# Layer norm in token rows instead of feature rows, in an eight-core layered attention kernel with hand-written engine orders

## The chip, the cores and the metric

One Trainium2 chip, 8 cores, each with its own batch row of 512 tokens and its own copy of all weights. The cores exchange nothing. The metric is the device time in microseconds of the slowest core. A core has TensorE (PE in the profile, PEld for its weight loads), VectorE (DVE), ScalarE (ACT), GpSimd (POOL) and SyncE (SP, which here only starts DMAs).

## The reference

`x` is 8 x 512 x 128, fp32. After a layer norm there are two branches: one causal attention (the gate attention), and six layers of windowed attention and feed-forward, whose result goes through SiLU and multiplies the first. Of a layer, what touches the change is the feed-forward half:

```python
def ffn_layer(x, g, bln, W1, b1, W2, b2):
    mu = x.mean(-1, keepdims=True)
    var = ((x - mu) ** 2).mean(-1, keepdims=True)
    xn = (x - mu) / jnp.sqrt(var + 1e-05) * g + bln
    a, gate = jnp.split(xn @ W1 + b1, 2, -1)
    return a * jax.nn.gelu(gate, approximate=False) @ W2 + b2
for i in range(6):
    x = attn_layer(shift_tokens(x), Wqkv[i], q_scale[i], k_scale[i], Wo[i]) + x
    x = ffn_layer(shift_tokens(x), ...) + x
```

## The kernel before

A core first runs the gate attention (until about 105 us), then the six layers. The layers are cut into 24 jobs: job n is layer n // 4 and token tile n % 4 (128 tokens). A job is a chain of kinds of work: `proj` 0 to 5 (PE: queries 0 and 1, keys 2 and 3, values 4 and 5, each 512 columns into one of two PSUM banks `pj`); for queries and keys ACT squares the bank (L427), DVE multiplies it by the rotary tables (L568) and later sums the squares (`squares`, L576), takes norms (`norms` 0 to 3, with a logarithm and an exponential on ACT between the first and the second, kind `seed`, L433 and L437); POOL adds (`add`, L325) and scales (`scale`, L333) the rotated halves; PE transposes them (`turn`, L760), ACT copies them out (L446); `score` (PE L774 and L781, DVE L605 and L609, ACT's exponential L451), `sum` (DVE L614 and L618, POOL L345), `turnp` (PE L792, ACT L457), `pv` (PE L810, ACT L462), `wo` (PE L819, DVE L625), then the layer norm, `up` (PE L845, ACT's GELU L479, DVE L642) and `down` (PE L853, DVE L652, which adds the residual and counts `x_ffn`).

Several jobs are in flight. Each engine works through one list in a fixed order: `plan(engine)` sorts the entries of `TIMES[engine]`, each at `PERIOD * n + at`, so only the order of these numbers matters, not their size. The list repeats with each job; in one turn of it PE does the projections of job n, the turns of job n-1 and n, the scores of job n-1, the attention output and the mean of job n-2, and the feed-forward of job n-3. The projections of job n wait for `x_ffn` of job n-4, the same tokens a layer earlier. ACT loads a table set twice in a job: the exponential's and the GELU's (L355).

The layer norm of a job before: features lie on partitions. PE centres (`mean`, L827: centring matrix as the weights, `xa` streamed), ACT squares the result (L467) and copies it to SBUF (L470); PE sums the squares over the partitions with a column of 1/128 (`var`, L832); DVE adds EPS (L598), POOL raises to the power -0.5 (L318), PE spreads the 128 values over all partitions (`wide`, L835), DVE multiplies (L631, `diag`) and applies gain and bias (L634, `xn`). Of POOL's other work, `tables` (L294) runs once a layer, and `tail` (L340) copies 32 columns of keys.

Of the kernel before, what the change touches and what calls it, by code (L numbers as in the profile page):

```python
# [7 lines left out]
CORES, S, D = 8, 512, 128  # L8
# [10 lines left out]
EPS = 1e-5  # L19
# [3 lines left out]
W2_AT, VEC_AT, SCALE_AT, WO_AT = 2 * FF, 2 * FF + 3 * D, 3 * INNER, 3 * INNER + 4 * DH  # L23
# [9 lines left out]
PERIOD = 18.48  # L33
TIMES = {
    "sync": [
        ("shift", 0, 25.36), ("proj", 0, 32.37), ("down", 0, 98.23), ("wo", 0, 113.29),
    ],
    "pool": [
        ("tables", 0, -91.08), ("add", 0, -75.90), ("add", 1, -68.77), ("scale", 0, -68.77), ("add", 2, -66.66),
        ("scale", 1, -66.17), ("scale", 2, -66.11), ("add", 3, -62.00), ("scale", 3, -58.67),  # L40
        ("tail", 0, -51.43), ("sum", 0, -45.30), ("sum", 1, -39.89), ("rstd", 0, -22.57),
    ],
    "act": [
        ("proj", 0, -26.04), ("proj", 1, -21.82), ("proj", 2, -16.16), ("proj", 3, -14.09), ("seed", 0, -9.67),
        ("proj", 4, -8.66), ("proj", 5, -7.70), ("turn", 0, -7.57), ("turn", 1, -1.52), ("turn", 2, 2.53),
        ("turn", 3, 5.90), ("score", 0, 9.73), ("score", 1, 10.88), ("turnp", 0, 12.14), ("pv", 0, 20.21),
        ("turnp", 1, 21.97), ("pv", 1, 23.96), ("mean", 0, 29.11), ("up", 0, 46.27),
    ],
    "dve": [
        ("proj", 0, -87.67), ("proj", 1, -87.22), ("squares", 0, -87.03), ("proj", 2, -85.69),  # L50
        ("squares", 1, -80.41), ("norms", 0, -80.17), ("proj", 3, -79.42), ("norms", 1, -78.19),
        ("norms", 2, -78.02), ("norms", 3, -76.88), ("score", 0, -58.22), ("sum", 0, -54.07),
        ("score", 1, -51.96), ("sum", 1, -51.53), ("wo", 0, -37.30), ("var", 0, -33.29), ("wide", 0, -25.42),
        ("up", 0, -19.03), ("down", 0, -16.43),
    ],
    "pe": [
        ("proj", 0, 34.32), ("proj", 1, 35.89), ("proj", 2, 39.29), ("proj", 3, 40.90), ("proj", 4, 46.82),
        ("proj", 5, 47.98), ("turn", 0, 50.22), ("turn", 1, 56.31), ("turn", 2, 58.20), ("turn", 3, 62.92),
        ("score", 0, 64.86), ("score", 1, 66.01), ("turnp", 0, 72.29), ("pv", 0, 75.78), ("turnp", 1, 77.34),
        ("pv", 1, 79.38), ("wo", 0, 83.54), ("mean", 0, 84.90), ("var", 0, 88.89), ("wide", 0, 95.95),  # L60
        ("up", 0, 100.98), ("down", 0, 102.82),
    ],
}

# [31 lines left out]
def build(nc, x_in, table_in, ident_in, mask_in, wqkv1_in, wo1_in, bo_in, wattn_dram, wffn_dram, out):  # L96
    fp32, bf16, i32 = mybir.dt.float32, mybir.dt.bfloat16, mybir.dt.int32
    ALU, ACT, AX = mybir.AluOpType, mybir.ActivationFunctionType, mybir.AxisListType

    with ExitStack() as ctx:  # L100
        def sb(name, shape, dt=fp32):
            return ctx.enter_context(nc.sbuf_tensor(name, shape, dt))
# [4 lines left out]
        def sem(name):  # L107
# [44 lines left out]
        pT = sb("pT", [128, 2, 4, 4, W])  # L152
        oT = sb("oT", [128, 2, PAIRS, 2, 2, W])

        xc = sb("xc", [128, 128])
        xc2 = sb("xc2", [128, 128])
        diag = sb("diag", [128, 128])
        xn = sb("xn", [128, 128])
        ffbuf = sb("ffbuf", [128, 2, 3, 128])
        gate, hid = ffbuf[:, 0, :, :], ffbuf[:, 1, :, :]  # L160
# [42 lines left out]
         o_ready, y_ready, x_attn) = (sem(name) for name in (  # L203
             "sc_ready mx_ready shifted_ready p_ready sum_ready ri_ready pn_ready tp_ready pt_ready pv_ready "
             "o_ready y_ready x_attn").split())
        (mean_ready, xc_ready, xc2_ready, var_ready, var_copied, rstd_ready, xn_step, wide_ready, xn_ready, up_ready,
         gate_ready, hid_ready, down_ready, x_ffn) = (sem(name) for name in (
             "mean_ready xc_ready xc2_ready var_ready var_copied rstd_ready xn_step wide_ready xn_ready up_ready "
             "gate_ready hid_ready down_ready x_ffn").split())
        edge_ready = sem("edge_ready")  # L210
        g_ready, gated, out_turned, res_ready = sem("g_ready"), sem("gated"), sem("out_turned"), sem("res_ready")
# [67 lines left out]
        def _(pool):  # L279
# [30 lines left out]
            for kind, n, i in plan("pool"):  # L310
                l, t = n // TT, n % TT
                if kind == "tables" and t == 0 and l:
                    layer_tables(l)
                elif kind == "rstd":

                    pool.wait_ge(var_copied, n + 1)
                    pool.wait_ge(wide_ready, n)
                    nc.gpsimd.tensor_tensor(rstd[:, :], var[:, :], half_neg[:, 0:1], ALU.pow).then_inc(rstd_ready, 1)  # L318
                elif kind == "add":

                    pool.wait_ge(prod_ready, 4 * n + i + 1)
                    part = slice(512 * (i % 2), 512 * (i % 2) + 512)
                    own = rot[:, i // 2, part].rearrange("p (h s d) -> p h s d", s=2, d=DH // 2)
                    other = rot_s[:, i // 2, part].rearrange("p (h s d) -> p h s d", s=2, d=DH // 2)[:, :, ::-1, :]
                    nc.gpsimd.tensor_tensor(own, own, other, ALU.add).then_inc(added, 1)  # L325
                elif kind == "scale":

                    qk, a = i // 2, i % 2
                    pool.wait_ge(rn_step, RN_STEPS * (n + 1))
                    pool.wait_ge(added, 4 * n + i + 1)  # L330
                    r3 = rot[:, qk, 512 * a:512 * a + 512].rearrange("p (h d) -> p h d", d=DH)
                    at = H * qk + H // 2 * a
                    nc.gpsimd.tensor_tensor(r3, r3, rn[:, n % 2, at:at + H // 2].unsqueeze(2).broadcast_to([128, H // 2, DH]),  # L333
                                            ALU.mult).then_inc(normed, 1)
                elif kind == "tail" and t:

                    pool.wait_ge(turn_out, 4 * n)

                    pool.wait_ge(sc_ready, past(UNITS * (n - TT + 1)))
                    nc.gpsimd.tensor_copy(kT[:, t, :, 0:W], kT[:, t - 1, :, 128:128 + W]).then_inc(tail_ready, 1)  # L340
                elif kind == "sum":
                    U = UNITS * n + i
                    pool.wait_ge(ri_ready, U + 1)
                    p3 = p[:, U % F_RING, :].rearrange("p (i k) -> p i k", i=8)
                    nc.gpsimd.tensor_tensor(p3, p3, rinv[:, U % F_RING, :].unsqueeze(2).broadcast_to([128, 8, 2 * W]),  # L345
                                            ALU.mult).then_inc(pn_ready, 1)

        @block.scalar
        def _(act):
# [63 lines left out]
            for kind, n, i in plan("act"):  # L413
# [49 lines left out]
                elif kind == "mean":  # L463
                    act.wait_ge(mean_ready, n + 1)

                    act.wait_ge(var_ready, n)
                    nc.scalar.activation(xc2[:, :], fb[:, 0, 0:128], ACT.Square).then_inc(xc2_ready, 1)  # L467

                    act.wait_ge(xn_ready, n)
                    nc.scalar.copy(xc[:, :], fb[:, 0, 0:128]).then_inc(xc_ready, 1)  # L470
                elif kind == "up":
                    tables(GELU)
                    act.wait_ge(wffn_in[l % 2], 16 * (l // 2 + 1))
# [16 lines left out]
        def _(dve):  # L490
# [9 lines left out]
            def chain(counter, start):  # L500

                steps = [start]

                def link(ins):
                    ins.then_inc(counter, 1)
                    steps[0] += 1
                    dve.wait_ge(counter, steps[0])
                return link
# [46 lines left out]
            for kind, n, i in plan("dve"):  # L555
# [37 lines left out]
                                                       op1=ALU.mult).then_inc(rn_step, 1)  # L593
                elif kind == "var":

                    dve.wait_ge(var_ready, n + 1)
                    dve.wait_ge(rstd_ready, n)
                    nc.vector.tensor_scalar(var[:, :], fb[:, 0, 128:129], EPS, None, ALU.add).then_inc(var_copied, 1)  # L598
                elif kind == "score":
                    U = UNITS * n + i  # L600
                    s4 = sc.rearrange("p b (i k) -> p b i k", k=2 * W)
# [23 lines left out]
                        done = nc.vector.tensor_tensor(xa[rows, own], tp[rows, 0, 0:128], x[rows, own], ALU.add)  # L625
                    done.then_inc(x_attn, 1)
                elif kind == "wide":
                    dve.wait_ge(wide_ready, n + 1)
                    dve.wait_ge(xc_ready, n + 1)
                    link = chain(xn_step, n)  # L630
                    link(nc.vector.tensor_tensor(diag[:, :], xc[:, :], fb[:, 0, 256:384], ALU.mult))  # L631
                    dve.wait_ge(wffn_in[l % 2], 16 * (l // 2 + 1))
                    dve.wait_ge(up_ready, 2 * n)
                    nc.vector.tensor_scalar(xn[:, :], diag[:, :], wffn[:, l % 2, VEC_AT:VEC_AT + 1],  # L634
                                            wffn[:, l % 2, VEC_AT + 1:VEC_AT + 2], ALU.mult, ALU.add).then_inc(xn_ready, 1)
                elif kind == "up":
                    dve.wait_ge(down_ready, n)
# [31 lines left out]
        def _(pe):  # L669
# [66 lines left out]
            for kind, n, i in plan("pe"):  # L736
# [86 lines left out]
                elif kind == "mean":  # L823
                    pe.wait_ge(x_attn, n + 1)

                    pe.wait_ge(hid_ready, 3 * n)
                    mm(fb[:, 0, 0:128], center_w[:, :], xa[:, 128 * t:128 * t + 128], start=True, stop=True).then_inc(mean_ready, 1)  # L827
                elif kind == "var":
                    pe.wait_ge(xc2_ready, n + 1)

                    pe.wait_ge(xc_ready, n + 1)
                    mm(fb[:, 0, 128:129], xc2[:, :], mean_w[:, 0:1], start=True, stop=True).then_inc(var_ready, 1)  # L832
                elif kind == "wide":
                    pe.wait_ge(rstd_ready, n + 1)
# [98 lines left out]
```

## Time and profile before

| | us |
|---|---|
| median of 3 runs | 553.81 (553.49 to 554.55) |
| the profiled execution | 554.91 |
| its span, slowest core (core 4) | 553.1 |
| spans of the eight cores | 543.1 to 553.1 |
| PE busy in the span | 510.1 (92%) |
| DVE busy | 436.1 (79%) |
| ACT busy | 367.0 (66%) |
| POOL busy | 347.3 (63%) |
| granted TensorE clock, mean of cores | 0.972 to 0.987 |

The span is first to last instruction of a core; the time of the execution is 1.8 us more. Busy time counts an engine's instructions only; the layers start at about 105 us and the last of their jobs ends near 548 us.

### The profile page before, as it was taken

What the parts mean: (1) busy time and instruction counts of PE and PEld (TensorE: products, weight loads), DVE (VectorE), ACT (ScalarE), POOL (GpSimd) and SP (SyncE); (2) the same over time, 40 slices, a digit from 0 to 9 for tenths busy, and PEclk for the clock granted to TensorE, in tenths of its full rate; (3) what the DMA queues carried; (4) which work ended last, traced back from release to release, by engine and by line L of the source; (5) the groups of instructions that cost most, each with busy time, mean ns of one, the idle gap of its engine ahead of it and who ended that gap; (6) DMA issues with size and microseconds to landing.
All of it is one profiled execution on the core that took longest, in us unless ns stands there. A gap on an engine that the chain in (4) does not pass through costs nothing.

```text
span 553.1 us, 22304 instructions; the slowest of 8 cores (543.1 to 553.1 us)
## 1 busy us (share of the span) xinstructions
PE 510.1 (92%) x9052; PEld 369.8 (67%) x9052; DVE 436.1 (79%) x896; ACT 367.0 (66%) x767; POOL 347.3 (63%) x363
## 2 busy tenths in 40 slices
PE   1789999778999999999999899999999999999884
PEld 1556656335677777767787677777777777777773
DVE  4677888467888888988889688898888998889433
ACT  1765555244677677786777667787777777777633
POOL 2266566367686587765867477676876767866310
PEclk9899999988999999999999899999999999999976
DMA  7300000231104112061111511025110221110100
GB/s 209 140 2 2 1 2 1 70 121 40 41 4 164 31 41 55 29 202 31 41 47 36 202 31 43 2 81 202 31 41 7 76 79 32 41 28 16 41 2 20
DMA packets 8181, 31.65 MB, mean 57 GB/s; under 512 B 1232, under 2 KB 2640, under 8 KB 7312
## 3 DMA queue, kind: packets, MB, share of 16 engines
q1 hardware_dynamic: 8080, 30.22, 17.6%
q8 instruction: 74, 1.21, 0.9%
q14 instruction: 27, 0.22, 0.1%
HBM read 18.16 MB, written 0.26 MB: 33 GB/s over the span
## 4 chain that ended last, share of the span: by engine, by line
PE 83%; issue 6%; DVE 6%; ACT 3%; POOL 1%; DMA 1%; POOLq 0%; ACTq 0%; DVEq 0%
PE pj L752 23%; PE so L810 9%; PE tp L819 8%; PE tq L760 8%; PE fb L845 6%; PE so L781 6%; PE so L693 4%; PE tp L792 4%; PE fb L853 3%; PE fb L693 3%; PE so L774 2%; PE fb L827 2%; PE tp L701 1%; PE tq L701 1%; PE fb L835 1%
## 5 line engine op out<-in xcount | busy, mean ns | idle before, releaser
L333 POOL TENSOR_TENSOR rots<-rots,rn 128x512 f32<-128x512 f32 x96 | 99.1, 1043 | 107.0 <-DVE rn L592 106.7
L752 PE MATMUL pj<-wattn,x 128*128 128x512 f32 x288 | 154.8, 620 | 4.0 <-DVE rots L568 3.8
L568 DVE TENSOR_TENSOR rots<-pj,ltable 128x1024 f32<-128x1024 f32 x96 | 116.8, 1224 | 23.3 <-ACT sq L427 17.2
L325 POOL TENSOR_TENSOR rots<-rots 128x512 f32<-128x512 f32 x96 | 122.1, 1273 | 5.3 <-DVE rots L568 5.2
L427 ACT ACTIVATE sq<-pj 128x512 f32<-128x512 f32 x96 | 57.5, 599 | 27.3 <-PE pj L752 26.1
L760 PEld LDWEIGHTS tq<-ident,rots 128*128 128x128 f32 x384 | 46.6, 142 | 41.5 <-issue 38.5
L302 POOL TENSOR_TENSOR p<-p,rinv 128x128 f32<-128x128 f32 (+3 forms) x64 | 46.1, 722 | 40.3 <-DVE rinv L543 39.5
L810 PEld LDWEIGHTS so<-pT,vbuf 64*64 64x64 f32 x3072 | 50.5, 137 | 25.2 <-ACT pT L457 20.2
L760 PE MATMUL tq<-ident,rots 128*128 128x128 f32 x384 | 60.2, 280 | 1.3 <-ACT qT L446 0.8
L355 ACT ACT_TABLE_LOAD x47 | 60.3, 1283 | 1.6 <-PEq L926 0.7
L810 PE MATMUL so<-pT,vbuf 64*64 64x32 f32 x3072 | 56.0, 222 | 3.8 <-ACT pT L457 1.9
L576 DVE TENSOR_REDUCE n<-sq 128x16 f32<-128x1024 f32 x48 | 58.2, 1213 | 1.3 <-ACT sq L427 0.4
L345 POOL TENSOR_TENSOR p<-p,rinv 128x512 f32<-128x512 f32 x48 | 50.1, 1044 | 13.5 <-DVE rinv L618 13.5
L752 PEld LDWEIGHTS pj<-wattn,x 128*128 128x128 f32 x288 | 44.4, 194 | 11.0 <-issue 9.9
L819 PE MATMUL tp<-oT,wattn 128*128 128x128 f32 x384 | 49.1, 281 | 0.0
L614 DVE TENSOR_REDUCE psums<-p 128x8 f32<-128x512 f32 x48 | 32.9, 686 | 19.6 <-ACT p L451 19.1
L462 ACT COPY oT<-so 128x512 f32<-128x512 f32 x48 | 28.1, 585 | 28.4 <-PE so L810 28.4
L819 PEld LDWEIGHTS tp<-oT,wattn 128*128 128x128 f32 x384 | 44.7, 191 | 2.1
L781 PE MATMUL so<-kT,qT 64*32 64x64 f32 x3072 | 41.1, 222 | 1.5 <-issue 1.5
L605 DVE TENSOR_REDUCE nmax<-so 128x8 f32<-128x512 f32 x48 | 33.1, 689 | 10.3 <-PE so L781 9.3
L845 PE MATMUL fb<-xn,wffn 128*114 128x128 f32 (+1 forms) x288 | 39.3, 291 | 0.9 <-DVE xn L634 0.8
L781 PEld LDWEIGHTS so<-kT,qT 64*32 64x32 f32 x3072 | 37.4, 105 | 3.3 <-issue 3.3
(116 smaller groups left out, 884.4 us busy)
## 6 DMA issues: line engine op xcount, KB each, us to landing
wattn<-in_wattn SPq DMA_DIRECT2D x6, 1664.0 KB, 9.8
vbuf<-vbuf SPq DMA_DIRECT2D x24, 384.0 KB, 3.5
wffn<-in_wffn SPq DMA_DIRECT2D x6, 537.5 KB, 5.4
wattn<-in_wattn SPq DMA_DIRECT2D x6, 512.0 KB, 9.8
vbuf<-vbuf SPq DMA_DIRECT2D x18, 128.0 KB, 3.4
table<-in_table SPq DMA_DIRECT2D x1, 512.0 KB, 14.1
xtok<-in_x SPq DMA_DIRECT2D x1, 256.0 KB, 3.6
sq<-in_wo SPq DMA_DIRECT2D x1, 256.0 KB, 5.0
```

The source lines that it names most:

```text
L325: nc.gpsimd.tensor_tensor(own, own, other, ALU.add).then_inc(added, 1)
L333: nc.gpsimd.tensor_tensor(r3, r3, rn[:, n % 2, at:at + H // 2].unsqueeze(2).broadcast_to([128, H // 2, DH]), ALU.mult).then_inc(normed, 1)
L355: nc.scalar.preload_act_table_set(name)
L427: nc.scalar.activation(sq[:, qkv, 512 * a:512 * a + 512], pj[:, a, :], ACT.Square).then_inc(sq_ready, 1)
L568: nc.vector.tensor_tensor(rots[:, qk::2, part].rearrange("p k (h d) -> p k h d", d=DH), src.unsqueeze(1).broadcast_to([128, 2, H // 2, DH] ...
L576: nc.vector.reduce_sum(n2[:, H * i:H * i + H], sq[:, i, :].rearrange("p (h d) -> p h d", d=DH), AX.X).then_inc(n2_ready, 1)
L752: mm(pj[:, i % 2, :], x[:, 128 * t:128 * t + 128], wattn[:, l % 2, 512 * i:512 * i + 512], start=True, stop=True).then_inc(proj_ready, 1)
L760: done = tr(tq[:, 0, 128 * i4:128 * i4 + 128], rot[:, qk, at:at + 128], ident[:, :])
L781: done = mm(sc[32 * c:32 * c + 32, r, at:at + 2 * W], qT[half, t, pair, W * win:W * win + W], kT[half, t, pair, W * win:W * win + 2 * W], ...
L810: done = mm(ob[64 * r:64 * r + 64, w, W * pair:W * pair + W], values[half, t, DH * h:DH * h + DH], pT[half, U % 2, 2 * r + pair // 4, pair ...
L819: done = mm(tp[:, 0, 0:128], wattn[:, l % 2, at:at + D], oT[:, n % 2, pair, :, :, :].rearrange("p a b c -> p (a b c)"), start=(pair == 0), ...
L845: done = mm(up_bank[j][0:rows, 128 * side:128 * side + 128], wffn[:, l % 2, first + FC * j:first + FC * j + rows], xn[:, :], start=True, s ...
```

## The change

The centred tokens are now computed with tokens on partitions (`mean`: `xa` as weights, centring matrix streamed). ACT squares them with an accumulator, which gives each token's variance in one instruction and its accumulator read. POOL adds EPS itself and then takes the power, with a wait between the two. DVE scales each row by its own scalar into `xs` (kind `var`), PE transposes `xs` (kind `wide`), and DVE applies gain and bias from PSUM. The `var` matmul, ACT's copy and DVE's product are gone. The orders of all five lists are new; the core of both parts:

```diff
-                    pool.wait_ge(var_copied, n + 1)
-                    pool.wait_ge(wide_ready, n)
+                    pool.wait_ge(var_ready, n + 1)
+                    pool.wait_ge(xs_ready, n)
+                    nc.gpsimd.tensor_scalar(var[:, :], var[:, :], EPS, None, ALU.add).then_inc(var_lifted, 1)
+                    pool.wait_ge(var_lifted, n + 1)
                     nc.gpsimd.tensor_tensor(rstd[:, :], var[:, :], half_neg[:, 0:1], ALU.pow).then_inc(rstd_ready, 1)
...
-                    act.wait_ge(var_ready, n)
-                    nc.scalar.activation(xc2[:, :], fb[:, 0, 0:128], ACT.Square).then_inc(xc2_ready, 1)
-
-                    act.wait_ge(xn_ready, n)
-                    nc.scalar.copy(xc[:, :], fb[:, 0, 0:128]).then_inc(xc_ready, 1)
+                    act.wait_ge(rstd_ready, n)
+                    nc.scalar.activation(xc2[:, :], fb[:, 0, 0:128], ACT.Square, scale=float(D) ** -0.5,
+                                         accum_out=var[:, :]).then_inc(var_ready, 1)
...
-                    dve.wait_ge(var_ready, n + 1)
-                    dve.wait_ge(rstd_ready, n)
-                    nc.vector.tensor_scalar(var[:, :], fb[:, 0, 128:129], EPS, None, ALU.add).then_inc(var_copied, 1)
+                    dve.wait_ge(rstd_ready, n + 1)
+                    dve.wait_ge(xs_turned, n)
+                    nc.vector.tensor_scalar(xs[:, :], fb[:, 0, 0:128], rstd[:, 0:1], None, ALU.mult).then_inc(xs_ready, 1)
...
-                    dve.wait_ge(wide_ready, n + 1)
-                    dve.wait_ge(xc_ready, n + 1)
-                    link = chain(xn_step, n)
-                    link(nc.vector.tensor_tensor(diag[:, :], xc[:, :], fb[:, 0, 256:384], ALU.mult))
+                    dve.wait_ge(xs_turned, n + 1)
                     dve.wait_ge(wffn_in[l % 2], 16 * (l // 2 + 1))
                     dve.wait_ge(up_ready, 2 * n)
-                    nc.vector.tensor_scalar(xn[:, :], diag[:, :], wffn[:, l % 2, VEC_AT:VEC_AT + 1],
+                    nc.vector.tensor_scalar(xn[:, :], fb[:, 0, 256:384], wffn[:, l % 2, VEC_AT:VEC_AT + 1],
...
-                    mm(fb[:, 0, 0:128], center_w[:, :], xa[:, 128 * t:128 * t + 128], start=True, stop=True).then_inc(mean_ready, 1)
-                elif kind == "var":
-                    pe.wait_ge(xc2_ready, n + 1)
-
-                    pe.wait_ge(xc_ready, n + 1)
-                    mm(fb[:, 0, 128:129], xc2[:, :], mean_w[:, 0:1], start=True, stop=True).then_inc(var_ready, 1)
+                    mm(fb[:, 0, 0:128], xa[:, 128 * t:128 * t + 128], center_w[:, :], start=True, stop=True).then_inc(mean_ready, 1)
                 elif kind == "wide":
-                    pe.wait_ge(rstd_ready, n + 1)
-                    mm(fb[:, 0, 256:384], rstd[:, 0:1].broadcast_to([128, 128]), ident[:, :], start=True,
-                       stop=True).then_inc(wide_ready, 1)
+                    pe.wait_ge(xs_ready, n + 1)
+                    tr(fb[:, 0, 256:384], xs[:, :], ident[:, :]).then_inc(xs_turned, 1)
```

The order, for one turn of each list, sorted from `TIMES` (the number in brackets is how many jobs behind the newest projection the entry is; entries without one belong to the newest):

```
PE before   proj0 turnp0[-2] proj1 turn1[-1] pv0[-2] proj2 turn2[-1] turnp1[-2] wide[-3] proj3 pv1[-2] turn3[-1]
            up[-3] score0[-1] wo[-2] proj4 down[-3] score1[-1] mean[-2] proj5 turn0 var[-2]
PE after    proj0 proj1 turn1[-1] pv0[-2] proj2 turnp1[-2] turn2[-1] proj3 wide[-3] pv1[-2] turn3[-1]
            up[-3] score0[-1] wo[-2] proj4 score1[-1] mean[-2] down[-3] proj5 turn0 turnp0[-1]
DVE before  proj0 proj1 squares0 proj2 wide[-3] squares1 norms0 proj3 norms1-3 score0[-1] up[-3] wo[-2]
            sum0[-1] down[-3] score1[-1] var[-2] sum1[-1]
DVE after   proj0 proj1 squares0 proj2 wide[-3] squares1 norms0 proj3 norms1-3 score0[-1] up[-3] wo[-2]
            sum0[-1] score1[-1] down[-3] sum1[-1] var[-2]
ACT before  proj0 turnp0[-2] proj1 turn1[-1] pv0[-2] proj2 turn2[-1] turnp1[-2] proj3 pv1[-2] turn3[-1] seed
            up[-3] score0[-1] proj4 mean[-2] proj5 score1[-1] turn0
ACT after   proj0 proj1 turn1[-1] pv0[-2] proj2 turnp1[-2] turn2[-1] proj3 pv1[-2] turn3[-1] seed
            up[-3] score0[-1] mean[-2] proj4 score1[-1] proj5 turn0 turnp0[-1]
POOL before add0 tail[-1] add1 scale0 add2 scale1 scale2 sum0[-1] add3 rstd[-2] scale3 sum1[-1]
POOL after  add0 add1 tail scale0 add2 scale1 scale2 sum0[-1] add3 rstd[-2] sum1[-1] scale3
SP before   shift, projection weights, output weights, feed-forward weights
SP after    shift, feed-forward weights, output weights, projection weights
```

## Rows read from the trace of the kernel before

**Rows 1.** Busy time by window: us, each engine, PE clock, DMA share

```profile
339.70:356.60 16.90, 16.90 (x354) 12.87 (x349) 15.08 (x29) 13.09 (x25) 12.19 (x14) 1.00 0.11 33
356.60:374.00 17.40, 17.35 (x351) 12.75 (x348) 15.61 (x29) 13.19 (x25) 13.84 (x14) 1.00 0.22 65
232.70:251.00 18.30, 17.02 (x350) 12.80 (x348) 15.41 (x30) 13.10 (x25) 12.68 (x14) 1.00 0.46 153
```

**Rows 2.** Chain that ended last, one turn of PE: start, us, what

```profile
322.86 0.42 PE fb L827 x2
323.28 0.86 PE pj L752 x2
324.14 0.44 PE tq L760 x4
324.57 0.12 PE fb L832 x2
324.69 0.97 PE pj L752 x2
...
330.39 0.22 PE fb L835 x2
...
339.77 0.42 PE fb L827 x2
```

**Rows 3.** Timeline of DVE: start, us, instruction

```profile
311.12 0.35 DVE L634 TENSOR_SCALAR xn<-diag,wffn 128x128 f32<-128x128 f32 x1
...
343.41 2.45 DVE L568 TENSOR_TENSOR rots<-pj,ltable 128x1024 f32<-128x1024 f32 x2
...
350.30 0.18 DVE L582 TENSOR_SCALAR n<-n 128x32 f32<-128x32 f32 x1
...
355.37 0.69 DVE L614 TENSOR_REDUCE psums<-p 128x8 f32<-128x512 f32 x1 [0.33 <-ACT p L451]
...
356.32 0.72 DVE L652 SCALAR_TENSOR_TENSOR x<-fb,wffn,xa 64x128 f32<-64x128 f32 x2
357.07 0.69 DVE L605 TENSOR_REDUCE nmax<-so 128x8 f32<-128x512 f32 x1
...
358.51 0.16 DVE L598 TENSOR_SCALAR var<-fb 128x1 f32<-128x1 f32 x1
```

**Rows 4.** Timelines of ACT and, last, PE, same turn

```profile
350.61 0.23 ACT L433 ACTIVATE logs<-n 128x32 f32<-128x32 f32 x1
...
354.70 0.63 ACT L451 ACTIVATE p<-p 128x512 f32<-128x512 f32 x1
...
358.34 1.10 PE L752 MATMUL pj<-wattn,x 128*128 128x512 f32 x2
```

**Rows 5.** Timeline of POOL, same turn

```profile
352.33 1.04 POOL L333 TENSOR_TENSOR rots<-rots,rn 128x512 f32<-128x512 f32 x1 [4.71 <-DVE rn L592]
...
357.56 1.28 POOL L325 TENSOR_TENSOR rots<-rots 128x512 f32<-128x512 f32 x1
```

**Rows 6.** Timelines of DVE and POOL one turn later

```profile
365.52 1.38 DVE L634 TENSOR_SCALAR xn<-diag,wffn 128x128 f32<-128x128 f32 x1
...
365.54 1.28 POOL L325 TENSOR_TENSOR rots<-rots 128x512 f32<-128x512 f32 x1
```

**Rows 7.** Groups by form: instruction, count | busy us, mean ns | idle before

```profile
L634 DVE TENSOR_SCALAR xn<-diag,wffn 128x128 f32<-128x128 f32 x24 | 12.5, 522 | 0.9
L609 DVE TENSOR_TENSOR p<-so,nmax 128x512 f32<-128x512 f32 x48 | 33.2, 692 | 5.0
L520 DVE TENSOR_TENSOR rots<-rots 128x512 f32<-128x512 f32 x1 | 0.7, 691 | 0.0
L395 ACT ACTIVATION_READ_ACCUMULATOR p<-fb,nmax 128x1 f32 x32 | 6.2, 195 | 0.0
L318 POOL TENSOR_TENSOR rstd<-var,half_neg 128x1 f32<-128x1 f32 x24 | 13.2, 549 | 13.4 <-DVE var L598 13.4
L283 POOL MEMSET half_neg<- 128x1 f32 x1 | 0.1, 98 | 0.0
```

More of the change, by code:

```diff
@@ L35 @@
     "sync": [
-        ("shift", 0, 25.36), ("proj", 0, 32.37), ("down", 0, 98.23), ("wo", 0, 113.29),
+        ("shift", 0, 54.971), ("proj", 0, 63.993), ("down", 0, 131.654), ("wo", 0, 134.246),
     ],
     "pool": [
-        ("tables", 0, -91.08), ("add", 0, -75.90), ("add", 1, -68.77), ("scale", 0, -68.77), ("add", 2, -66.66),
-        ("scale", 1, -66.17), ("scale", 2, -66.11), ("add", 3, -62.00), ("scale", 3, -58.67),
-        ("tail", 0, -51.43), ("sum", 0, -45.30), ("sum", 1, -39.89), ("rstd", 0, -22.57),
+        ("tables", 0, -100.475), ("add", 0, -65.118), ("add", 1, -63.365), ("tail", 0, -57.866),
@@ L42 @@
+        ("scale", 0, -55.326), ("add", 2, -54.853), ("scale", 1, -53.947), ("scale", 2, -52.783),
+        ("add", 3, -51.487), ("scale", 3, -46.927), ("sum", 0, -33.106), ("sum", 1, -28.912),
+        ("rstd", 0, -14.400),
     ],
     "act": [
-        ("proj", 0, -26.04), ("proj", 1, -21.82), ("proj", 2, -16.16), ("proj", 3, -14.09), ("seed", 0, -9.67),
-        ("proj", 4, -8.66), ("proj", 5, -7.70), ("turn", 0, -7.57), ("turn", 1, -1.52), ("turn", 2, 2.53),
-        ("turn", 3, 5.90), ("score", 0, 9.73), ("score", 1, 10.88), ("turnp", 0, 12.14), ("pv", 0, 20.21),
@@ L47 @@
-        ("turnp", 1, 21.97), ("pv", 1, 23.96), ("mean", 0, 29.11), ("up", 0, 46.27),
+        ("proj", 0, -34.316), ("proj", 1, -34.104), ("proj", 2, -30.034), ("proj", 3, -26.169),
+        ("seed", 0, -24.486), ("proj", 4, -23.213), ("proj", 5, -21.465), ("turn", 0, -18.282),
+        ("turn", 1, -14.916), ("turn", 2, -8.041), ("turn", 3, -6.626), ("score", 0, -5.237),
+        ("score", 1, -4.549), ("turnp", 0, 0.460), ("pv", 0, 5.884), ("turnp", 1, 9.069), ("pv", 1, 11.659),
+        ("mean", 0, 13.357), ("up", 0, 31.053),
@@ L48 @@
     ],
     "dve": [
[L50 to L54, printed above, removed]
+        ("proj", 0, -79.074), ("proj", 1, -78.430), ("squares", 0, -76.092), ("proj", 2, -75.572),
@@ L55 @@
+        ("squares", 1, -72.249), ("norms", 0, -71.231), ("proj", 3, -70.960), ("norms", 1, -69.863),
+        ("norms", 2, -68.465), ("norms", 3, -67.972), ("score", 0, -49.055), ("sum", 0, -45.294),
+        ("score", 1, -44.089), ("sum", 1, -42.739), ("wo", 0, -27.368), ("var", 0, -24.233),
+        ("wide", 0, -17.220), ("up", 0, -10.287), ("down", 0, -7.126),
     ],
     "pe": [
-        ("proj", 0, 34.32), ("proj", 1, 35.89), ("proj", 2, 39.29), ("proj", 3, 40.90), ("proj", 4, 46.82),
-        ("proj", 5, 47.98), ("turn", 0, 50.22), ("turn", 1, 56.31), ("turn", 2, 58.20), ("turn", 3, 62.92),
@@ L59 @@
-        ("score", 0, 64.86), ("score", 1, 66.01), ("turnp", 0, 72.29), ("pv", 0, 75.78), ("turnp", 1, 77.34),
-        ("pv", 1, 79.38), ("wo", 0, 83.54), ("mean", 0, 84.90), ("var", 0, 88.89), ("wide", 0, 95.95),
-        ("up", 0, 100.98), ("down", 0, 102.82),
+        ("proj", 0, 0.972), ("proj", 1, 2.078), ("proj", 2, 6.035), ("proj", 3, 8.886), ("proj", 4, 12.791),
+        ("proj", 5, 16.370), ("turn", 0, 17.439), ("turn", 1, 21.452), ("turn", 2, 26.378), ("turn", 3, 29.369),
+        ("score", 0, 29.915), ("score", 1, 32.503), ("turnp", 0, 37.635), ("pv", 0, 40.578),
@@ L62 @@
+        ("turnp", 1, 43.397), ("pv", 1, 47.714), ("wo", 0, 49.747), ("mean", 0, 51.653), ("wide", 0, 65.206),
+        ("up", 0, 66.540), ("down", 0, 70.469),
     ],
@@ L153, in build @@
         oT = sb("oT", [128, 2, PAIRS, 2, 2, W])
-        xc = sb("xc", [128, 128])
         xc2 = sb("xc2", [128, 128])
-        diag = sb("diag", [128, 128])
+        xs = sb("xs", [128, 128])
         xn = sb("xn", [128, 128])
@@ L205, in build @@
              "o_ready y_ready x_attn").split())
-        (mean_ready, xc_ready, xc2_ready, var_ready, var_copied, rstd_ready, xn_step, wide_ready, xn_ready, up_ready,
+        (mean_ready, var_ready, var_lifted, rstd_ready, xs_ready, xs_turned, xn_ready, up_ready,
          gate_ready, hid_ready, down_ready, x_ffn) = (sem(name) for name in (
-             "mean_ready xc_ready xc2_ready var_ready var_copied rstd_ready xn_step wide_ready xn_ready up_ready "
+             "mean_ready var_ready var_lifted rstd_ready xs_ready xs_turned xn_ready up_ready "
              "gate_ready hid_ready down_ready x_ffn").split())
```

## The prediction

> **What bounds the kernel now.** I read the page first: PE is busy for 92% of the span and holds 83% of the chain that ended last. Then busy time by window, one window for each turn of the lists, from one `mean` on PE to the next. In an ordinary turn PE is busy for all of it, at full clock [rows 1], and the chain for such a turn is PE alone: 24 pieces from one mean (322.86) to the next (339.77), 16.9 us with no gap [rows 2]. The timeline puts the mean at 339.70 and 356.57, so I take 16.87 us for a turn. DVE has about 15 us of work in it, ACT 13, POOL 12. So PE's own work is the price of a turn, and DVE is next.
>
> Two kinds of turn are longer. In the first job of layers 2 to 5 the turn is 17.4 us, the second row [rows 1]. Four others, in which the next projection weights are coming in (DMA share 0.46), are longer too, as the one of 18.3 in the third row [rows 1]; the chain calls what PE waits for there "issue", nothing of another engine.
>
> From the first job's mean to the 22nd's there are 21 turns; the change acts there. The gate attention (some 105 us) is not touched. The filling and the emptying of the pipeline are, by their order.
>
> **PE's work.** The 1-column matmul of `var` costs 0.12 itself and makes the projection behind it 0.97 instead of 0.86: 0.23 us goes [rows 2]. The broadcast of `wide` is two passes, 0.22; a transpose of 128 columns is a quarter of the 0.44 for four, 0.11: another 0.11 goes [rows 2]. The mean keeps its size with its operands swapped: 0.42 [rows 2]. Together 0.34 us less in a turn: 16.87 - 0.34 = 16.53.
>
> **The other engines' work.** ACT loses a copy and gets an accumulator read, 0.195 [rows 7]; that is even. DVE loses the 1-element `var` (0.16, [rows 3]) and the product (about 0.28), and gets the row scaling `xs`, which I have not seen: below is 0.16 (the same kind of instruction on one element [rows 3]), above 0.35 (the undisturbed `xn` at 311.12 [rows 3]). It is nearer to the upper end, 0.3; DVE comes out 0.1 lower. POOL gets an addition on one column: between 0.10 (a memset of one column) and 0.55 (the power of one column) [rows 7]. I take 0.2, since an addition has no power to compute, plus 0.1 for the wait on itself. DVE gives POOL no work. None of this touches PE's bound as long as all arrive in time, which is the question.
>
> **The new order.** Laying PE's pieces [rows 2] end to end in the new order from proj0 = 0 gives: proj2 3.3, wide 6.0, up 7.7, score1 12.7, mean 13.6, down 13.9, turnp0 16.0, next proj0 16.5. I then followed the longest road through the other engines that comes back to proj0:
>
> - proj0 lands 1.02, ACT's square 0.60, and 0.16 for two handovers: the first product on DVE starts at 1.8.
> - From there to the end of `norms` 0 DVE took 343.41 to 350.48 [rows 3], 7.07 us, with 0.21 of waiting; the old product (0.31 start to start) is gone from it and `xn` may take 0.07 more: 6.62.
> - ACT then runs logarithm, exponential, table load, GELU, table load and exponential: 350.61 to 355.33 [rows 4], with handovers 4.80 to DVE's sum.
> - sum and reciprocal 0.95 (355.37 to 356.32), score maximum and shift 1.44 (357.07 to 358.51), down 0.72 [rows 3], 0.03 to count it.
> - proj0 of the job four later must load its weights, which are these tokens, after that: 0.19.
>
> 1.02 + 0.60 + 0.16 + 6.62 + 4.80 + 0.95 + 1.44 + 0.75 + 0.19 = 16.53. That is as long as PE's own work. Before, down stood ahead of score1, 1.44 earlier, and the tokens were ready by 357.07 [rows 3], 1.3 us before the projection that needs them, 358.34 [rows 4]. So the new order spends that reserve. The second road, from DVE's shift over ACT's exponential, value copy and two PSUM copies (four starts of about 0.5) to ACT's square, comes out within 0.1 of this one. The third is POOL's: from the norms it needs 5.23 for scale, add, two scales and the sum's product (352.33 to 357.56, [rows 5]), 1.23 for add 3, 0.3 + 0.6 for the new rstd; `xs` behind it on DVE ends 0.4 us before the first product of the next job would start. Behind the addition's wait on POOL are sum1 and scale3, needed by turnp1 and turn3 two and four us later: covered. In the order turnp0 needs sum0's product at 16.0 and has it at 15.5. Two roads that tie will not mesh perfectly; I take 16.55 for a turn.
>
> **The long turns of layers 2 to 5.** Here `xn` takes 1.38 us instead of 0.35: it starts within 0.02 us of POOL's add (1.28) and ends with it [rows 6]. The mean of 522 ns over 24 [rows 7] against 346 undisturbed is four such cases ((522 - 346) x 24 = 4.2 us, about 1.03 each). PE pays 17.42 - 16.87 = 0.55 for each. After the change `xn` reads PSUM. The tensor_scalar of `var`, which reads PSUM, ran its 0.16 us at 358.51 [rows 3] in the middle of POOL's add from 357.56 to 358.84 [rows 5]. So the clash should go: 4 x 0.55 = 2.2 us. The Trainium skill, "VectorE: DVE Perf Modes", section "Why PSUM operands drop a tier", says that the mode which spends both SBUF read ports on one source is not open to a PSUM source. By that rule the same clash is gone; the trace agrees so far as the `var` row goes.
>
> Reading PSUM could also cost. I count 0.07 for `xn`, since the two-source product on 512 elements takes 0.692 from PSUM (L609) and 0.691 from SBUF alone (L520) [rows 7]. The Trainium skill, the same page, section "The TRN2 errata — SBUF-src ops pay a fixed extra latency per instruction", gives VectorE 62 more fixed cycles for a PSUM source, an estimate of 0.065 us on `xn`, on the first road; by it the turn would be 0.065 and the whole 1.4 us longer. The rows of L609 and L520 do not show it.
>
> **Filling and emptying.** In the first turns turnp0 now stands ahead of proj0 and may have to wait for POOL: 0 to +1 us. At the end score1 of the last job no longer stands behind a down (0.7 to 0.8 us on PE and on DVE), but the last chain has the weight load of tokens (0.19) and POOL's addition (0.3) in it, for the `var` matmul and its handovers: 0 to -1. I take them as 0 together. SP's weight loads are asked for in another order within a turn, layers before they are needed; what lands when is not on the path. The issue waits remain: four turns, of which one costs 18.3 - 16.87 = 1.4 us [rows 1].
>
> **The sum.** 21 x (16.87 - 16.55) = 6.7, and 2.2 for the clashes: 8.9 us. The profiled execution, span 553.1 and 1.8 around it, would come to 546.0. It lies 1.1 above the median of 553.81, which comes to 544.9. A difference under 0.2% (1.1 us) could not be told from none.
>
> **Rivals.** *A: the roads are longer than PE.* Every handover that I have at 0.03 to 0.13, `xs`, `xn` and POOL's addition can be larger. If a turn comes out at 16.75 to 16.87, PE shows a short wait for DVE in each, the order's gain is lost and the clashes alone are saved: 553.8 - 2.2 = 551.6, or 549.1 at 16.75. For it: three roads within 0.4 us of the bound. Against: each piece is measured in this trace, in the same neighbourhood.
>
> *B: slower, by down behind score1.* proj0 waits for the tokens of four jobs before. Decisive is when DVE's down ends: it may be 0.05 late at no cost, and from 0.45 late (a turn of 16.97, which uses up the clashes' 2.2) the kernel is slower. This needs, for one, that `norms` 0 (a small SBUF instruction of the kind that clashed) meets POOL's `tail` copy of 0.4 in each turn: by my table norms 0 starts at 8.2 and the tail at 8.5, when turn 3 is out. A turn of 17.1 gives 553.8 + 21 x 0.23 - 2.2 = 556.4. Against: a clash delays the very instruction that would clash, so it cannot hold in each turn.
>
> *C: the roads mesh and the fetch waits fall well.* 16.53 and a us or two less of issue waits: 542 to 543. For it: the eight cores differ by 10 us with the same program.
>
> *D: the edit does nothing to PE.* If the transpose took two passes as the broadcast did and the projection behind it stayed at 0.97, only 0.12 would go: 553.8 - 2.5 - 2.2 = 549.1. Against: all transposes in [rows 2] are 0.11 a piece.
>
> **How the numbers follow.** My forecast, with C as its lower edge, 541.5 to 548.5: 0.66. A and D, 548.5 to 552.7: 0.17. Within 1.1 us of before: 0.07. B, above that: 0.10. Faster is 0.66 + 0.17 = 0.83. The range reaches from C's edge, 541, to A's far end, 552.5, which leaves under 2 in 10 outside.
>
> **What the profile after should show.** `mean` to `mean` on PE 16.5 to 16.6 in most turns, and the first job of a layer no longer than the others; no L634 above 0.5 us; PE's wait in front of proj0, if any, below 0.1 and put down to DVE's L652 or to nothing; POOL's EPS addition near 0.2; four issue waits as before. I would be wrong if PE waited 0.3 or more in each turn before proj0, proj2 (for the first product) or turnp0 (for POOL's L345), if L582 were stretched by the tail copy, or if the new row scaling were held up by rstd.

## The result, and the profile after

The changed kernel takes 548.46 us (546.50 to 550.16) against 554.18 beside it: ratio 0.9893, 95% interval 0.9854 to 0.9932. Run again later it gave 0.9890 (0.9864 to 0.9916). It is faster, by 5.7 us where I had said 8.9. In some executions the cores of one die run at a lower granted clock and take longer; the ratios here are worked out without these executions, the medians in us in the table below include them.

The page of the changed kernel, its slowest core (6):

```profile
span 546.3 us, 22112 instructions; the slowest of 8 cores (537.0 to 546.3 us)
...
PE 503.3 (92%) x8980; PEld 361.8 (66%) x8980; DVE 427.6 (78%) x872; ACT 363.8 (67%) x767; POOL 354.0 (65%) x387
...
L750 PE MATMUL pj<-wattn,x 128*128 128x512 f32 x288 | 151.2, 620 | 4.1 <-DVE rots L569 3.6
```

PE did 6.8 us less. Busy time by window for an ordinary turn, the first turn of a layer, and one in which projection weights are coming in; they answer to [rows 1]:

```profile
321.90:338.50 16.60, 16.60 (x349) 12.45 (x346) 14.49 (x27) 13.04 (x25) 11.82 (x14) 1.00 0.09 27
338.50:355.10 16.60, 16.60 (x348) 12.43 (x345) 14.74 (x28) 12.95 (x25) 14.46 (x15) 1.00 0.12 35
232.60:255.00 22.40, 18.51 (x347) 14.01 (x345) 15.20 (x29) 13.00 (x25) 12.65 (x14) 0.92 0.48 150
```

The exception for the first turn of a layer is gone. The third window is one turn of 22.46 us on this core: PE stood for 3.9 us at one place, with nothing of another engine behind it, and the granted clock averaged 0.92. From mean to mean the 21 turns of this core read 16.37, 18.85, 16.53, 16.72, 16.66, 22.46, 16.53, 16.66, 16.65, 17.08, and so on; 16.66 is the median. Together they are 357.9 us, against 363.9 on the slowest core of before. What lies outside the 21 turns is 188.4 against 189.2.

The chain of one such turn, to be read beside [rows 2]:

```profile
355.21 0.42 PE fb L825 x2
355.63 0.67 PE fb L845 x6
...
357.59 0.44 PE tp L790 x4
358.03 1.84 PE pj L750 x4
...
364.17 0.11 PE fb L828
364.28 1.06 PE so L808 x64
...
371.87 0.31 PE fb L825
```

The transpose is 0.11, as said. Down (L845) now follows the mean (L825), and projections 0 and 1 are one piece, 1.84 where two at 0.86 would be 1.72. The operations that I had to size, by form:

```profile
L321 POOL TENSOR_TENSOR rstd<-var,half_neg 128x1 f32<-128x1 f32 x24 | 13.6, 567 | 2.0
L632 DVE TENSOR_SCALAR xn<-fb,wffn 128x128 f32<-128x128 f32 x24 | 9.7, 403 | 4.9 <-PE fb L828 4.9
L599 DVE TENSOR_SCALAR xs<-fb,rstd 128x128 f32<-128x128 f32 x24 | 8.4, 351 | 6.9 <-POOL rstd L321 6.7
L319 POOL TENSOR_SCALAR var<-var 128x1 f32<-128x1 f32 x24 | 5.4, 225 | 9.8 <-ACT xc L470 9.8
```

`xn` takes 0.40, 0.06 more than from SBUF (I took 0.07), the row scaling 0.35 (I took 0.3; the upper end was right), POOL's addition 0.22 (0.2).

### The profile page after: what moved, and what is told of

Read it like the earlier page. It is cut to its first block, busy times and chain, and to the rows that moved or that the text cites. A ratio compares the mean times of both kernels' runs of the same rounds, so it can differ in the third digit from the quotient of the medians.

```text
span 546.3 us, 22112 instructions; the slowest of 8 cores (537.0 to 546.3 us)
## 1 busy us (share of the span) xinstructions
PE 503.3 (92%) x8980; PEld 361.8 (66%) x8980; DVE 427.6 (78%) x872; ACT 363.8 (67%) x767; POOL 354.0 (65%) x387
## 4 chain that ended last, share of the span: by engine, by line
PE 81%; issue 6%; POOL 5%; DVE 5%; ACT 3%; DMA 1%; ACTq 0%; DVEq 0%; POOLq 0%
PE pj L750 21%; PE so L808 9%; PE tp L817 8%; PE tq L758 7%; PE fb L837 6%; PE so L779 5%; PE so L691 4%; PE tp L790 4%; PE fb L845 3%; PE fb L691 3%; POOL rots L328 2%; PE so L772 2%; PE fb L825 2%; POOL rots L336 1%; PE tp L699 1%
## 5 line engine op out<-in xcount | busy, mean ns | idle before, releaser
L750 PE MATMUL pj<-wattn,x 128*128 128x512 f32 x288 | 151.2, 620 | 4.1 <-DVE rots L569 3.6
L569 DVE TENSOR_TENSOR rots<-pj,ltable 128x1024 f32<-128x1024 f32 x96 | 115.4, 1222 | 30.4 <-ACT sq L430 24.6
L750 PEld LDWEIGHTS pj<-wattn,x 128*128 128x128 f32 x288 | 46.2, 194 | 23.4 <-issue 21.1
L817 PE MATMUL tp<-oT,wattn 128*128 128x128 f32 x384 | 50.6, 286 | 0.0
L817 PEld LDWEIGHTS tp<-oT,wattn 128*128 128x128 f32 x384 | 46.0, 196 | 2.1
L454 ACT ACTIVATE p<-p 128x512 f32<-128x512 f32 x48 | 30.3, 631 | 24.9 <-DVE p L610 24.7
```

The source lines that it names most:

```text
L569: nc.vector.tensor_tensor(rots[:, qk::2, part].rearrange("p k (h d) -> p k h d", d=DH), src.unsqueeze(1).broadcast_to([128, 2, H // 2, DH] ...
L750: mm(pj[:, i % 2, :], x[:, 128 * t:128 * t + 128], wattn[:, l % 2, 512 * i:512 * i + 512], start=True, stop=True).then_inc(proj_ready, 1)
L817: done = mm(tp[:, 0, 0:128], wattn[:, l % 2, at:at + D], oT[:, n % 2, pair, :, :, :].rearrange("p a b c -> p (a b c)"), start=(pair == 0), ...
```

## The experiments

Twelve kernels in three sets of four, each set on one chip and timed in five rounds beside the kernel before; the ratios are to that. A "turn" is PE's mean to the next mean, in the turns without an issue wait behind them. The changed kernel's first measurement, ahead of the sets, leads the table.

| run | us | ratio (95% interval) | turn |
|---|---|---|---|
| changed kernel | 548.46 | 0.9893 (0.9854 to 0.9932) | 16.66 |
| new arithmetic, old order | 551.12 | 0.9936 (0.9914 to 0.9958) | 16.79 |
| the same, row scaling moved | 547.30 | 0.9874 (0.9856 to 0.9893) | 16.54 |
| old arithmetic, new order | 558.65 | 1.0084 (1.0054 to 1.0114) | 17.3 |
| before, xn from PSUM | 551.75 | 0.9964 (0.9937 to 0.9990) | 16.87 |
| changed, cut loads | 545.13 | 0.9831 (0.9797 to 0.9866) | 16.66 |
| before, cut loads | 551.67 | 0.9937 (0.9913 to 0.9961) | 16.87 |
| changed, down ahead of score 1 | 580.91 | 1.0480 (1.0446 to 1.0515) | 18.00 |
| changed, no reload | 542.51 | 0.9794 (0.9761 to 0.9827) | 16.66 |
| old order, scaling moved, cut loads | 541.51 | 0.9776 (0.9749 to 0.9804) | 16.54 |
| changed, one copy of ACT moved | 547.12 | 0.9884 (0.9853 to 0.9914) | 16.66 |
| changed, again | 547.86 | 0.9890 (0.9864 to 0.9916) | 16.66 |
| row scaling moved, again | 545.40 | 0.9836 (0.9807 to 0.9866) | 16.54 |

**Which part gives what.** Four runs split the change. First the new arithmetic with the five lists in their old order:

```diff
 # TIMES of the kernel before, less
-        ("var", 0, 88.89),          # PE
```

> The new layer norm in the old order of every list (the var matmul simply missing). Theory 1 (PE's work sets the turn only if the others arrive): PE's own work is 16.53 us a turn, but DVE meets the row scaling ahead of sum 1 and waits there for POOL's power, which in the kernel before began only 0.3 us after DVE's var: rstd is some 1.2 us late for it, sum 1 and the next job's first product slip by 0.8, PE waits before its third projection. Turn 16.8 to 17.1, 551 to 555 us. Rival (the new arithmetic is the whole gain, the order does nothing): turn 16.53 to 16.66, 545 to 548 us.

It came as theory 1 had it: turn 16.79, 551.1 us. The waits of one turn (who waited, for whom, us in total, times, longest):

```profile
DVE xs L597 <- POOL rstd L319: 1.2, 1, 1.2
...
PE pj L748 <- DVE rots L567: 0.2, 1, 0.2
```

DVE stands 1.2 us in front of the row scaling, and PE then waits 0.2 for the first product, which is about the whole of 16.79 - 16.53. So the arithmetic needs one entry of the order changed. With only that:

```diff
-        ("var", 0, -33.29),         # DVE
+        ("var", 0, -32.90),
```

> As the run before, with one entry moved: DVE's row scaling behind sum 1. Theory 1: DVE finds rstd ready, down still stands ahead of score 1, so the tokens of four jobs before are there in time: turn 16.53, no wait on PE, 545 us, 2 to 3 us better than the changed kernel. Rival (the rest of the new order is needed to keep DVE and ACT in step): turn 16.66 or more, 548 us or more.

The turn is 16.53 to 16.54, as PE's sum said, with the transpose in it and no wait. One turn of its core 2, first PE's weight loads, then DVE:

```profile
371.19 0.30 PEld L823 LDWEIGHTS fb<-center_w,xa 128*128 128x128 f32 x2
371.41 0.30 PEld L748 LDWEIGHTS pj<-wattn,x 128*128 128x128 f32 x2
371.95 0.14 PEld L756 LDWEIGHTS tq<-ident,rots 128*128 128x128 f32 x1 [0.24 <-issue]
372.38 0.36 PEld L756 LDWEIGHTS tq<-ident,rots 128*128 128x128 f32 x3 [0.29 <-issue]
372.71 0.30 PEld L748 LDWEIGHTS pj<-wattn,x 128*128 128x128 f32 x2
```

```profile
370.95 0.71 DVE L648 SCALAR_TENSOR_TENSOR x<-fb,wffn,xa 64x128 f32<-64x128 f32 x2
371.69 0.69 DVE L604 TENSOR_REDUCE nmax<-so 128x8 f32<-128x512 f32 x1
```

Down stands ahead of score 1 (L604), as before the change, and ends at 371.66. Projection 0, the second behind the mean (L823), loads its tokens at 372.71, 1.05 us later. So this order keeps the reserve that the new one spends, and PE's sum still sets the turn. The time was 547.3, not the 545 that I expected; run again it was 545.4. Then the order without the arithmetic:

```diff
 # the kernel before, with TIMES of the changed one and
+        ("var", 0, 54.550),         # PE, behind turn 0
```

> The old layer norm in the new order (its var matmul put behind turn 0). Theory 1: the order alone costs PE 0.1 us a turn by what stands next to what (two projections in a row, a projection ahead of score 1, the first projection waiting for the tokens): turn 17.0, and the long xn stays: 556 to 558 us. Rival (the order itself gains): below 552 us.

558.65 us: with the old arithmetic the order loses 0.8%. Where nothing is late its turn is 16.82 to 16.84, no more than before, so the new neighbours on PE cost nothing, against theory 1; but 12 of the 21 turns of the slowest core are 17.25 or longer. Core 3, which has few issue waits, shows two kinds, four turns of each. Rows of one pair, DVE, POOL and PE, then DVE, PE's weight load and PE in the next turn:

```profile
275.37 1.40 DVE L636 TENSOR_SCALAR xn<-diag,wffn 128x128 f32<-128x128 f32 x1
275.42 1.26 POOL L327 TENSOR_TENSOR rots<-rots 128x512 f32<-128x512 f32 x1
276.82 1.57 PE L847 MATMUL fb<-xn,wffn 128*114 128x128 f32 x12 [0.38 <-DVE xn L636]
...
285.26 0.71 DVE L654 SCALAR_TENSOR_TENSOR x<-fb,wffn,xa 64x128 f32<-64x128 f32 x2
286.19 0.30 PEld L754 LDWEIGHTS pj<-wattn,x 128*128 128x128 f32 x2 [0.41 <-issue]
286.22 1.96 PE L754 MATMUL pj<-wattn,x 128*128 128x512 f32 x4 [0.21 <-DVE x L654]
```

In turns of 17.5 (the first of them 17.25) `xn` meets POOL's add again and PE waits up to 0.38 for it. In turns of 17.26, right behind them, PE waits 0.21 in front of projection 0 for DVE's down, and the load of the tokens begins 0.22 behind down's end (285.97). So the order alone loses by the clash, which the new arithmetic does not have, and by the reserve that it spends on the tokens. Last, the clash:

```diff
-                    link(nc.vector.tensor_tensor(diag[:, :], xc[:, :], fb[:, 0, 256:384], ALU.mult))
+                    link(nc.vector.tensor_tensor(fb[:, 0, 384:512], xc[:, :], fb[:, 0, 256:384], ALU.mult))
...
-                    nc.vector.tensor_scalar(xn[:, :], diag[:, :], wffn[:, l % 2, VEC_AT:VEC_AT + 1],
+                    nc.vector.tensor_scalar(xn[:, :], fb[:, 0, 384:512], wffn[:, l % 2, VEC_AT:VEC_AT + 1],
```

> The kernel before with one thing changed: DVE writes the product to PSUM and xn reads it there. Theory 1 (xn read SBUF alone and was held up by POOL's add): the first turn of layers 2 to 5 falls from 17.42 to 16.9, all xn near 0.40 us, 552.0 us (0.996). Rival (these turns are long for another reason, POOL's tables): they stay at 17.42 and the time at 554.2.

0.9964, 2.0 us (0.5 to 3.5 by the interval). The group of `xn` in this run, and one of the four cases in which POOL's add begins with it:

```profile
L634 DVE TENSOR_SCALAR xn<-fb,wffn 128x128 f32<-128x128 f32 x24 | 9.8, 410 | 0.9
...
362.82 0.41 DVE L634 TENSOR_SCALAR xn<-fb,wffn 128x128 f32<-128x128 f32 x1
362.82 1.27 POOL L325 TENSOR_TENSOR rots<-rots 128x512 f32<-128x512 f32 x1
```

The mean of 522 ns [rows 7] is 410, and the first turns of layers 2 to 5 are 17.06, 17.03, 16.87 and 16.87 on its slowest core, where they were 17.42. The same engine and instruction, now from PSUM, is not held up by POOL; that was the cause. The Trainium skill, "VectorE: DVE Perf Modes", "Why PSUM operands drop a tier", has the faster mode with both SBUF read ports closed to a PSUM source; these 24 instructions, all between 409 and 412 ns, agree.

**What makes 16.66 of 16.53.** In the changed kernel a turn of 16.53 follows each turn with an issue wait, and then it is 16.66 again. Two such places side by side, all in the timelines of core 6: PE's mean, its weight loads, DVE's down, and projections 0 and 1.

```profile
321.94 0.49 PE L825 MATMUL fb<-center_w,xa 128*128 128x128 f32 x2
...
338.48 0.49 PE L825 MATMUL fb<-center_w,xa 128*128 128x128 f32 x2
```

```profile
324.56 0.30 PEld L750 LDWEIGHTS pj<-wattn,x 128*128 128x128 f32 x2
...
341.23 0.30 PEld L750 LDWEIGHTS pj<-wattn,x 128*128 128x128 f32 x2
341.76 0.19 PEld L750 LDWEIGHTS pj<-wattn,x 128*128 128x128 f32 x1 [0.24 <-issue]
```

```profile
323.45 0.71 DVE L650 SCALAR_TENSOR_TENSOR x<-fb,wffn,xa 64x128 f32<-64x128 f32 x2
...
340.30 0.71 DVE L650 SCALAR_TENSOR_TENSOR x<-fb,wffn,xa 64x128 f32<-64x128 f32 x2
```

```profile
324.67 1.88 PE L750 MATMUL pj<-wattn,x 128*128 128x512 f32 x4
...
341.26 1.96 PE L750 MATMUL pj<-wattn,x 128*128 128x512 f32 x4
```

In the turn of 16.53 down ended at 324.16, 0.40 before the tokens were loaded as weights, 2.62 behind the mean. In the other it ended at 341.01, and the load began 0.22 later, 2.75 behind the mean: 0.13 behind its place, the whole difference of the two turns. In the profile's rows the start of projection 0 slips by 0.05 and the pair takes 0.08 more. The other turns of this core agree. From the second to the 21st, the load stands at 2.62 in each of the three in which down ends 2.28 or less behind the mean, and 0.22 behind down's end in all the others but one (0.27). The profile calls none of this a wait for DVE here; in the run of the order alone it does. Two more runs test it. One puts down back ahead of score 1:

```diff
-        ("down", 0, -7.126),        # DVE
+        ("down", 0, -7.30),
```

> The changed kernel with one entry of DVE's list back in its old place: down ahead of score 1. Theory 1 (the turn of 16.66 is a ring over DVE and ACT, score 1's shift, ACT's exponential, three copies, the square, the first product): the tokens arrive 1.4 us earlier but the ring gets 0.72 longer: turn 17.2 to 17.4, 559 to 563 us. Rival (only the late tokens hold PE up): turn 16.53, 546 us.

Both theories missed: 580.9 us, turn 18.00. From its timelines (core 3), DVE, then ACT, PE's weight load and PE:

```profile
362.65 0.72 DVE L650 SCALAR_TENSOR_TENSOR x<-fb,wffn,xa 64x128 f32<-64x128 f32 x2 [0.80 <-PE fb L845]
```

```profile
365.45 0.57 ACT L426 COPY vbuf<-pj 128x512 f32<-128x512 f32 x1
366.14 0.30 PEld L750 LDWEIGHTS pj<-wattn,x 128*128 128x128 f32 x2 [1.76 <-issue]
366.17 1.10 PE L750 MATMUL pj<-wattn,x 128*128 128x512 f32 x2 [0.96 <-ACT vbuf L426]
```

PE's list has down behind the mean, so DVE waits 0.80 for it, and score 1, its exponential and the value copy behind it (ACT, in order) come 1.5 us later than in the changed kernel instead of 0.72; projection 1, which needs that bank, waits 0.96 us in nineteen of twenty turns, and its load begins 0.12 behind the end of the copy (366.02). The place of down on DVE and its place on PE have to be moved together. The other run moves one copy of ACT:

```diff
-        ("turnp", 0, 0.460),        # ACT
+        ("turnp", 0, 2.744),
```

> The changed kernel with one entry of ACT's list moved: the copy of turnp 0 behind the square of projection 0 instead of ahead of it. Theory 1 (turn 16.66 is a ring over ACT's copies and that square; without waits it is 16.53, as in the run of the old order): the square starts up to 0.5 us earlier, the ring is shorter, PE's turn 16.53 to 16.60, the time 1 to 2.5 us less. Rival (the 0.13 is PE's own, by what stands next to what): turn stays 16.66.

The turn stays 16.66, the time too (0.9884, interval over both). One projection 0 and its square (core 6):

```profile
337.76 1.96 PE L750 MATMUL pj<-wattn,x 128*128 128x512 f32 x4
338.89 0.60 ACT L430 ACTIVATE sq<-pj 128x512 f32<-128x512 f32 x1 [0.39 <-PE pj L750]
```

The square begins 1.13 behind projection 0, as it did in the changed kernel (341.26 and 342.39), and now ACT stands 0.39 for PE. So the copies had not held it up, and the ring is not the one over them. Of the two roads that I had within 0.1 us of each other the one over the tokens is left, and the weight loads above show it at the place where it closes. A third way back, over ACT's value copy to projection 1, this run did not move. In the changed kernel that copy ends at 341.52 (ACT's rows below, its square last) and the load of projection 1 begins at 341.76; where PE does wait for the copy, in the run before this one, 0.12 is enough. So it had 0.12 to spare, hardly less than the 0.13 that the tokens cost, and it would be next.

```profile
340.95 0.57 ACT L426 COPY vbuf<-pj 128x512 f32<-128x512 f32 x1
...
342.39 0.60 ACT L430 ACTIVATE sq<-pj 128x512 f32<-128x512 f32 x1
```

A run that only brings the tokens earlier, with everything else of the new order kept, was not made.

**The issue waits.** Two kernels with the load of projection weights (1664 KB) cut in four, started at half-turn distances, and one without it:

```diff
+            def load_part(l, part):
+                cols = slice(WO_AT // PARTS * part, WO_AT // PARTS * (part + 1))
+                sp.dma_start(wattn[:, l % 2, cols], wattn_dram[128 * l:128 * (l + 1), cols]).then_inc(wqkv_in[l % 2], 16)
...
                 if kind == "shift":
+                    if n >= TT and t < 2 and l + 1 < DEPTH:
+                        load_part(l + 1, 1 + 2 * t)
...
-                    load_projections(l + 2)
+                    load_part(l + 2, 0)
+                elif kind == "proj" and n >= TT and t == 0 and l + 1 < DEPTH:
+                    load_part(l + 1, 2)
```

> The changed kernel with each 1664 KB load of projection weights cut into four of 416 KB, started half a turn apart instead of at once. Theory 1 (PE's issue waits come from its instruction fetch standing behind that load): no issue wait over 0.2 us in the turns, all turns 16.53 to 16.8, the cores within 3 us of each other, 541 to 543 us. Rival (the waits come from something else): same time, 548 us, cores 9 us apart.

> The kernel before with the same cut loads. Theory 1: 547 to 549 us, so that the change is worth 6 to 7 us (1.2%) when the issue waits are out of both, as the median core of the two kernels says (7 us). Rival: 554 us.

```diff
-                    load_projections(l + 2)
+                    sp.dma_start(wattn[:, l % 2, 0:4], wattn_dram[128 * (l + 2):128 * (l + 3), 0:4]).then_inc(wqkv_in[l % 2], 16)
```

> The changed kernel that loads 4 instead of 3328 columns of projection weights for layers 2 to 5 (they reuse those of layers 0 and 1, so the output is another). Theory 1: the issue waits are gone, as with the cut loads, 540 to 543 us. Rival: 548 us.

Both cut kernels gained 0.6%, half of what I expected. The one without a reload, which computes layers 2 to 5 with the weights of layers 0 and 1, gained 1.0% over the changed kernel, with its cores 2.0 us apart (537.7 to 539.7) where they had been 9.3 apart. So most of the issue waits hang on the loads of projection weights. On core 0 three of four long turns went with the cut; one remained near 245 us, in the timeline of the changed kernel with cut loads:

```profile
245.23 0.68 PE L789 MATMUL so<-kT,qT 64*32 64x64 f32 x44 [2.79 <-issue]
```

There the window from 235 to 252 holds two of the parts, 512 KB of output weights and others, and without a reload a wait of 0.8 to 1.6 us is still at the same place on five of the eight cores. I did not cut these loads. That it is PE's instruction fetch which stands behind them I only infer from the word "issue" and the DMA share. The profile does list instruction packets; in the changed kernel one falls between 246 and 247 us, inside the wait that ends at 249.03, but no row ties it to the wait:

```profile
249.03 0.68 PE L779 MATMUL so<-kT,qT 64*32 64x64 f32 x44 [3.89 <-issue]
...
q8 instruction: 1, 0.02, 6.0%
```

**Both together.** The old order with the row scaling moved, and the cut loads:

> The old order with only DVE's row scaling moved behind sum 1 (547.3 us, turns of 16.53), and the cut loads of projection weights besides. If the two gains add (the cut loads gave 0.6% on either kernel): 543.5 to 544.5 us, ratio 0.981. If the cut loads disturb the ring-free order: 546 us or more.

541.5 us, ratio 0.9776: 1.2% faster than the changed kernel and 2.2% than the one before. Its page:

```profile
span 539.2 us, 22130 instructions; the slowest of 8 cores (535.0 to 539.2 us)
```

The changed kernel and the one with the row scaling moved ran again beside it:

> The changed kernel unchanged, beside the others on the same chip: ratio 0.989, turn 16.66.

> The old order with DVE's row scaling behind sum 1, unchanged, on the same chip as the changed kernel. By the turns (16.53 against 16.66, 21 of them) it should be 2 to 3 us faster than the changed kernel; if the issue waits cover it, no difference.

545.40 against 547.86: 2.5 us, close to what 21 turns of 0.13 would give (2.7). In their first measurements the two were 0.2% apart in ratio, here 0.5%, each time with intervals that overlap or touch; the direction is the same both times, the size is not firm.

## Why the prediction was right, and where it was short

*PE's work.* Right. 0.34 us less a turn gives 16.53, and the turns of 16.53 in the changed kernel and in the run with the row scaling moved are that number.

*The longest road.* I had its parts at 16.53, as long as PE's own work, and took 16.55. It is 16.66. The term that was mis-sized is the end of the road, from DVE's down to PE. I had 0.03 for the handover and 0.19 for the load of the tokens as weights; the load began only 0.22 behind down's end, and projection 0 starts 0.11 behind its load where nothing is late (324.56 to 324.67; in the late turn the row has 0.03 and 0.08 more for the pair), together 0.33 for 0.22. ACT's part took 4.87 for 4.80; my own rows, 350.48 to 355.37, give 4.89. Score 1 took 1.40 for 1.44; the rest was within 0.01. These are the 0.13 between 16.53 and 16.66. Of it 0.11 was not in my 16.55, and in 21 turns that is 2.3 us of the 3.2 that are missing. The 0.07 that I took for `xn` does not follow from the two equal rows named for it; it measured 0.06, which was luck. DVE's rows of one turn (core 6), from the end of `norms` 0 to down:

```profile
349.55 0.18 DVE L583 TENSOR_SCALAR n<-n 128x32 f32<-128x32 f32 x1
...
354.60 0.69 DVE L615 TENSOR_REDUCE psums<-p 128x8 f32<-128x512 f32 x1 [0.33 <-ACT p L454]
...
355.56 0.69 DVE L606 TENSOR_REDUCE nmax<-so 128x8 f32<-128x512 f32 x1
...
356.96 0.71 DVE L650 SCALAR_TENSOR_TENSOR x<-fb,wffn,xa 64x128 f32<-64x128 f32 x2
```

*The clash of xn with POOL.* Right in cause, and in size as far as it can be told: 2.2 said, 2.0 measured alone (0.5 to 3.5), and the turns of 17.42 fall to 16.87.

*The issue waits.* I left them as they were. On the slowest core of the profiled run they were 6.2 us in the changed kernel and 4.7 in the one before. Cores with few of them, core 5 before and core 3 after with 1.2 us each, have 358.7 and 351.4 us in the 21 turns, 7.3 apart. So some 1.5 us of the shortfall on the slowest core is this. The mean of the 21 turns over all eight cores falls by 6.4, from 360.7 to 354.2, and 21 x 0.21 with 2.2 for the clashes is 6.6: there the turn of 16.66 is all that is missing. As the cores differ more by it than the kernels do, the slowest of eight is a blunt gauge for a gain of this kind.

*Filling and emptying.* 0 said, -0.8 measured. With 2.3 and 1.5 this makes 3.0 of the 3.2. The measured 548.46 lies 0.04 inside the edge of my forecast's band (541.5 to 548.5), which is luck; its interval reaches into that of A.

*The rivals.* A (the roads longer than PE) is what happened in part, between my case and its edge of 16.75. B needed down to end 0.45 late; it ended 0.13 too late for a turn of 16.53. The tail copy and norms 0 did not meet: norms 0 had 0.18 us in all 24 jobs. C and D did not occur.

*What I did not ask.* Whether the new order was needed. I costed it as a loss of reserve and found no gain in it. It has none: the arithmetic with one entry moved is at least as fast as the whole, and the order costs 0.8% with the old arithmetic and 0.13 us a turn with the new.

## What to carry to other kernels

When a software pipeline is bound by one engine, work out both that engine's own sum and the longest ring that comes back to it through the others; where they tie, each handover into a PE weight load deserves its measured price, and a moved entry has to be followed on every engine that handles the same piece. When new arithmetic comes with a new order, try it in the old order first and move only the entry that waits. Spread large weight loads over the loop before judging a change of one per cent by the slowest core.

## What the runs showed of the hardware

A VectorE tensor_scalar of 128 elements from SBUF to SBUF took 1.38 us when it began with a GpSimd instruction of 1.28, and 0.35 alone; the same reading PSUM took 0.41 when it began with a GpSimd instruction of 1.27. From the end of a VectorE instruction to the weight load on PE that needed its output passed 0.22 us; from the end of a ScalarE copy that freed a PSUM bank to the weight load behind it 0.12. Cutting a 1664 KB load into four spaced parts took 0.6% off an eight-core program that never waits for the data itself.
